# Cross attention rebuilt from folded, query-major scores to paired heads with transposed scores

## The edit

Heads are worked two at a time (a pair, 8 in a batch). For each pair the audio keys and values are projected; scores are formed with keys on the partitions and queries along the free axis. The two heads of a pair use the two halves of the array: its rows in the scores, its columns in the sum over values. ACT copies the scores to SBUF, DVE reduces them over tiles, the array transposes what is left, DVE finishes the maximum, the array spreads it over partitions into PSUM, DVE subtracts it, ACT takes the exponential in place. POOL adds the tiles for the denominator, the array sums them over partitions, and ACT inverts. Fills (projections and small work) are placed in each pair's step through two PSUM banks; the previous pair's sum over values is issued after the present pair's scores, across the border of a batch too. The folding of the weights is gone.

```diff
-                def score(n, i):
...
-                    tile, keys = slice(t * P, (t + 1) * P), slice(512 * i, 512 * i + CHUNK[i])
-                    for j, (q, k_part) in enumerate(((qh, cTh), (qh, cTl), (ql, cTh))):
-                        mm = nc.tensor.matmul(ring[k % RING][:, 0:CHUNK[i]], q[:, h % 2, tile],
-                                              k_part[:, keys], start=(j == 0), stop=(j == 2))
...
+SG_T = 2
+SGROUPS = AT // SG_T
+FIRST_T = 8
+SLOTS = AT + 1
+PIECES = ((0, FIRST_T), (FIRST_T + 1, SLOTS))
...
+STEP_SCORES, STEP_MAX, STEP_SUB, STEP_EXP, STEP_SUM, STEP_PROB, STEP_ALL_FAR, STEP_FAR = 2, 3, 3, 3, 4, 4, 5, 6
...
+SMALL = {0: [("tq", 1), ("tq", 2), ("tq", 3), ("kt", 0), ("kt", 1), ("s", 0, 0), ("s", 0, 1), ("s", 0, 2), ("s", 0, 3)],
+         1: [("cp", 3), ("out", 0), ("out", 1)],
+         2: [("s", 1, 0), ("s", 1, 1), ("s", 1, 2), ("s", 1, 3)],
+         3: [("vc", 0), ("vc", 1)],
+         6: [("c", 0, 0), ("c", 1, 0), ("cp", 0), ("c", 0, 1), ("c", 1, 1), ("cp", 1), ("xt",)],
+         7: [("ct", 0), ("c", 0, 2), ("ct", 1), ("c", 1, 2), ("ct", 2), ("cp", 2), ("k", 0, 0), ("c", 0, 3), ("k", 0, 1),
+             ("c", 1, 3), ("k", 0, 2), ("tq", 0)]}
+def step_fills(p):
+    keys = [("k", p + 1, i) for i in range(3)] if p + 1 < HP else []
+    return [("v", p, i) for i in range(3)] + keys + SMALL.get(p, [])
+def by_dve(item):
+    return item[0] in ("cp", "out") or (item[0] == "s" and item[1] == 0 and item[2] % 2 == 1)
...
+            def pair_keys(b, item):
+                _, p, i = item
+                if p == 0:
+                    wait_kept(pe, b, ("ct", i))
+                bank = take_bank(b, item)
+                nc.tensor.matmul(bank[:, :], w["ka"][:, p * P:(p + 1) * P], ctxT[:, i * SPAN:(i + 1) * SPAN],
+                                 start=True, stop=True).then_inc(fill_ps, 1)
+            def pair_values(b, item):
+                _, p, i = item
+                bank = take_bank(b, item)
+                for t in range(4):
+                    at = i * SPAN + t * P
+                    mm = nc.tensor.matmul(bank[:, t * P:(t + 1) * P], ctxT[:, at:at + P], w["va"][:, p * P:(p + 1) * P],
+                                          start=True, stop=True)
+                mm.then_inc(fill_ps, 1)
...
+            def scores(b, p):
+                q = b * HP + p
+                if p == 0:
+                    wait_kept(pe, b - 1, ("k", 0, 2), ("tq", 0))
+                else:
+                    wait_kept(pe, b, ("k", p, 2))
+                for g in range(SGROUPS):
+                    wait_past(pe, s_sb, q * SGROUPS + (g - 1))
+                    for i in range(SG_T):
+                        kt = SG_T * g + i
+                        for o in range(2):
+                            rows = slice(CD * o, CD * o + CD)
+                            mm = nc.tensor.matmul(ps_s[g % 2][:, o, i, :], kT[rows, kt * P:(kt + 1) * P], qT[rows, p, :],
                                                   start=True, stop=True)
...
-                def attend(h, half):
...
-                    for kt in range(*HALVES[half]):
-                        m = min(P, AUD - kt * P)
-                        mm = nc.tensor.matmul(ps_u[:, 0:S], cx[0:m, kt, :], pT[0:m, h % 2, kt, :],
+                    mm.then_inc(s_ps, 1)
+            def turn_max(q):
+                pe.wait_ge(maxed, q + 1)
+                wait_past(pe, shifted, q * 4)
+                for o in range(2):
+                    for t in range(TT):
+                        mm = nc.tensor.transpose(ps_m[:, o, t * P:(t + 1) * P], best[:, o, t * P:(t + 1) * P],
+                                                 ident[:, :])
+                mm.then_inc(turned, 1)
+            def spread_max(q):
+                pe.wait_ge(neg_ready, q + 1)
+                for o in range(2):
+                    for t in range(TT):
+                        j = 2 * o + t
+                        mm = nc.tensor.transpose(ps_m[:, o, t * P:(t + 1) * P], negmax[:, j:j + 1].broadcast_to([P, P]),
+                                                 ident[:, :])
+                mm.then_inc(spread, 1)
+            def attend(b, q, p):
+                wait_kept(pe, b, ("v", p, 2))
+                wait_past(pe, normed, q)
+                for kt in range(AT):
+                    if kt in (0, FIRST_T):
+                        pe.wait_ge(exps, 4 * q + (2 if kt == 0 else 4))
+                    for o in range(2):
+                        rows = slice(CD * o, CD * o + CD)
+                        mm = nc.tensor.matmul(ps_u[rows, 0, :], v[:, kt, rows], sT[p % 2][:, o, slot_of(kt), :],
                                               start=(kt == 0), stop=(kt == AT - 1), skip_group_check=True)
...
+                mm.then_inc(u_ps, 1)
+            def denominators(q):
+                pe.wait_ge(totals, q + 1)
+                for o in range(2):
+                    rows = slice(CD * o, CD * o + CD)
+                    mm = nc.tensor.matmul(ps_u[rows, 1, :], ones[:, 0:CD], total[:, o, :], start=True, stop=True,
+                                          skip_group_check=True)
+                mm.then_inc(den_ps, 1)
+            def turn(b):
+                for p in range(HP):
+                    q = b * HP + p
+                    fills = step_fills(p)
+                    scores(b, p)
+                    if is_real(q - 1):
+                        attend(b if p else b - 1, q - 1, (p - 1) % HP)
+                    make(b, *fills[0:2])
+                    turn_max(q)
+                    make(b, fills[2])
+                    spread_max(q)
+                    make(b, *fills[3:])
+                    if is_real(q - 1):
+                        denominators(q - 1)
...
+            def keep_scores(q, p):
+                wait_past(act, den_ps, q - 1)
+                for g in range(SGROUPS):
+                    act.wait_ge(s_ps, q * SGROUPS + (g + 1))
+                    slot = slot_of(SG_T * g)
+                    nc.scalar.activation(sT[p % 2][:, :, slot:slot + SG_T, :], ps_s[g % 2][:, :, :, :], ACT.Copy)\
+                        .then_inc(s_sb, 1)
+            def exponentials(q, p, piece):
+                for o in range(2):
+                    act.wait_ge(shifted, 4 * q + (2 * piece + o + 1))
+                    tiles = sT[p % 2][:, o, :, :]
+                    if piece == 0:
+                        ins = nc.scalar.activation(tiles[:, 0:FIRST_T, :], tiles[:, 0:FIRST_T, :], ACT.Exp)
+                    else:
+                        nc.scalar.activation(tiles[:, FIRST_T + 1:SLOTS - 1, :], tiles[:, FIRST_T + 1:SLOTS - 1, :], ACT.Exp)
+                        ins = nc.scalar.activation(tiles[:, SLOTS - 1, :], tiles[:, SLOTS - 1, :], ACT.Exp, bias=cut[:, 0:1])
+                    ins.then_inc(exps, 1)
+            def invert_denominators(q):
+                act.wait_ge(den_ps, q + 1)
+                nc.scalar.activation(rden[:, :], ps_u[:, 1, :], ACT.Ln).then_inc(den_ln, 1)
+                act.wait_ge(den_ln, q + 1)
+                nc.scalar.activation(rden[:, :], rden[:, :], ACT.Exp, scale=-1.0).then_inc(den_inv, 1)
...
+            def turn(b):
+                own.restart()
+                for p in range(HP):
+                    q = b * HP + p
+                    fills = step_fills(p)
+                    keep_scores(q, p)
+                    keep(b, *fills[0:6])
+                    exponentials(q, p, 0)
+                    keep(b, *fills[6:])
+                    if is_real(q - 1):
+                        invert_denominators(q - 1)
+                    exponentials(q, p, 1)
+                    if p == 1 and is_real(q - HP):
+                        ln_inverse_std(b - 1)
+                    if p == STEP_EXP:
+                        act.wait_ge(ti_sub, b + 1)
+                        nc.scalar.activation(sti[:, :, :, :], sti[:, :, :, :], ACT.Exp).then_inc(ti_exp, 1)
                 own.settle()
...
+            def add_tiles(q, p):
+                tiles = sT[p % 2]
+                hold_past(pool, totals, q)
+                pool.wait_ge(exps, 4 * q + 2)
+                for n, (a, d) in enumerate(((0, 2), (4, None), (6, None), (9, None), (11, None))):
+                    if n == 3:
+                        pool.wait_ge(exps, 4 * q + 4)
+                    if n:
+                        pool.wait_ge(parted, 5 * q + n)
+                    left = part[:, :, :, :] if n else tiles[:, :, a:a + 2, :]
+                    d = a if n else d
+                    nc.gpsimd.tensor_tensor(part[:, :, :, :], left, tiles[:, :, d:d + 2, :], ALU.add).then_inc(parted, 1)
+                pool.wait_ge(parted, 5 * q + 5)
+                hold_past(pool, den_ps, q)
+                nc.gpsimd.tensor_tensor(total[:, :, :], part[:, :, 0, :], part[:, :, 1, :], ALU.add).then_inc(totals, 1)
...
+            def maxima(q, p):
+                tiles = sT[p % 2]
+                dve.wait_ge(s_sb, q * SGROUPS + FIRST_T // SG_T)
```

(42 more changed lines are left out.)

## What the kernel has to compute

```python
H, D, SCALE = 16, 64, 64 ** -0.5
q = _heads(x @ Wq)
ctx_a = context[:, TEXT + IMG:]                      # 1508 rows
...                                                  # text stream with relative positions
def stream(W_k, W_v, ctx):
    kh = _heads(ctx @ W_k)
    vh = _heads(ctx @ W_v)
    a = jax.nn.softmax(jnp.einsum('bihd,bjhd->bhij', q, kh) * SCALE, axis=-1)
    return jnp.einsum('bhij,bjhd->bihd', a, vh)
out = out + stream(Wk_ip, Wv_ip, ctx_i) * (jnp.tanh(alpha) + 1.0)
out = out + stream(Wk_ap, Wv_ap, ctx_a) * (jnp.tanh(beta) + 1.0)
return out.reshape(b, nq, INNER) @ Wo + bo
```

## Baseline

| what | value |
|---|---|
| time, median of 3 | 7524.31 us (7522.45 to 7527.09) |
| profiled execution | 7531.09 us, its span 7529.4 us |
| PE busy | 6024.1 us, 80% |
| PE weight loads (PEld) | 4916.5 us, 65% |
| DVE busy | 4783.9 us, 64% |
| ACT busy | 2796.8 us, 37% |
| POOL busy | 874.0 us, 12% |

### Its profile

The page is one execution under the profiler, slowest core; times in us unless marked ns, Lnnn a source line. Parts: engine busy times, 40 slices in busy tenths (PEclk is TensorE's granted clock), DMA queues, the critical chain, the costliest instruction groups (busy, mean ns, idle before and its releaser), DMA issues. The chain is left out here.

```text
span 7529.4 us, 105075 instructions
## 1 busy us (share of the span) xinstructions
PE 6024.1 (80%) x34026; PEld 4916.5 (65%) x34026; DVE 4783.9 (64%) x8642; ACT 2796.8 (37%) x7299; POOL 874.0 (12%) x343
## 2 busy tenths in 40 slices
PE   6777899767000169999999999999999999997798
PEld 3443788656000158877877887787788778886576
DVE  7889444436989747766766676677667666764212
ACT  5555444311000024444444444444444444442234
POOL 4444000000007500000000000000000000000000
PEclk8888999878555589999999999999999999998899
DMA  0000000020000010000000000000000000000000
GB/s 15 8 8 7 19 8 10 27 80 0 0 0 2 9 60 18 24 19 12 18 19 22 14 18 20 12 18 24 19 12 18 20 16 20 18 14 17 11 8 14
DMA packets 255517, 128.53 MB, mean 17 GB/s; under 512 B 143402, under 2 KB 247874, under 8 KB 252738
## 3 DMA queue, kind: packets, MB, share of 16 engines
q1 hardware_dynamic: 255041, 122.57, 5.9%
HBM read 71.81 MB, written 50.72 MB: 16 GB/s over the span
## 5 line engine op out<-in xcount | busy, mean ns | idle before, releaser
L2160 PE MATMUL cross_ps_u<-cross_pT,cross_cx 128*128 128x256 f32 (+1 forms) x6144 | 1416.3, 380 | 0.5 <-ACT cross_uT L2281 0.5
L2380 DVE COPY cross_pT<-cross_fill 128x512 f32<-128x512 f32 x1024 | 704.8, 688 | 837.1 <-PE cross_fill L2089 791.8
L2160 PEld LDWEIGHTS cross_ps_u<-cross_pT,cross_cx 128*128 128x128 f32 (+1 forms) x6144 | 1139.0, 190 | 147.2 <-ACT cross_uT L2281 0.9
L2403 DVE TENSOR_REDUCE cross_max<-cross_ring 128x1 f32<-128x512 f32 (+1 forms) x1536 | 1037.1, 679 | 266.0 <-PE cross_ring L2075 258.3
L2310 ACT ACTIVATE cross_prob<-cross_ring,cross_negmax 128x512 f32<-128x512 f32 (+1 forms) x1536 | 1025.7, 676 | 484.6 <-DVE cross_negmax L2406 484.2
L2089 PE MATMUL cross_fill<-const_ident,cross_prob 128*128 128x128 f32 (+1 forms) x6144 | 940.5, 275 | 133.9 <-ACT cross_prob L2310 83.1
L2089 PEld LDWEIGHTS cross_fill<-const_ident,cross_prob 128*128 128x128 f32 (+1 forms) x6144 | 731.7, 140 | 370.4 <-issue 123.2
L2075 PE MATMUL cross_ring<-cross_cTh,cross_qh 128*128 128x512 f32 (+1 forms) x1536 | 738.7, 481 | 38.6 <-issue 29.3
L1696 PE MATMUL dout_ps<-dout_w,delta_o 128*128 x512 | 63.0, 287 | 792.1 <-DMA dout_w<-in_delta_out_dram 782.5
L2281 ACT ACTIVATE cross_pT<-cross_fill 128x384 f32<-128x384 f32 (+1 forms) x1024 | 337.1, 382 | 904.3 <-PE cross_fill L2089 903.0
L2075 PE MATMUL cross_ring<-cross_cTh,cross_ql 128*128 128x512 f32 (+1 forms) x1536 | 607.8, 396 | 0.0
(11 more groups left out here) (385 smaller groups left out, 10352.4 us busy)
## 6 DMA issues: line engine op xcount, KB each, us to landing
skew_rel_dram<-cross_ext SPq DMA_DIRECT2D x16, 1632.0 KB, 5.3
cross_cs<-in_ctx_dram SPq DMA_DIRECT2D x16, 704.0 KB
cross_rel<-skew_rel_dram SPq DMA_DIRECT2D x16, 616.0 KB, 5.1
skew_prob_dram<-cross_pcat SPq DMA_DIRECT2D x16, 616.0 KB, 5.4
ffn_w<-in_ffn_w_dram SPq DMA_DIRECT2D x32, 256.0 KB, 2.8
experts_w<-in_moe_w_dram SPq DMA_DIRECT2D x16, 256.0 KB, 3.0
dproj_wpad<-in_delta_w_dram SPq DMA_DIRECT2D x1, 3000.0 KB, 10.9
cross_pcat<-skew_prob_dram SPq DMA_DIRECT2D x16, 152.0 KB, 3.5
```

Of the source, the lines that this page charges most:

```text
L2160: mm = nc.tensor.matmul(ps_u[:, 0:S], cx[0:m, kt, :], pT[0:m, h % 2, kt, :], start=(kt == 0), stop=(kt == AT - 1), skip_group_check=True)
L2380: return nc.vector.tensor_copy(dst, src)
L2403: own.count(nc.vector.tensor_reduce(max3[:, n % 2, i:i + 1], ring[k % RING][:, 0:CHUNK[i]], AX, ALU.max))
```

## A guess before measuring

The array bounded cross attention before; now a chain within each pair would. Steps summed to 254 us a batch, 262 with hand-overs, 265 with imperfect overlap: 90 us more over 16 batches, less about 15 for folding, 7600 us (7150 to 8150).

## On the chip

Slower: a run takes 8.3% more time than it did.

The changed kernel takes 8154.39 us (median of 4 runs, 8141.85 to 8161.92) beside 7525.7 us before in the same comparison: a ratio of 1.0833, 95% interval 1.0814 to 1.0852. It is slower by some 629 us. The profiled execution has a span of 8140.1 us.

A forecast was written before the change was run, and what follows sets the result against it.

The forecast's parts named there:

- The step that failed: Start of each pair's step: scores, sum over values and two projections take 13 us before the maximum is transposed.
- DVE's reductions: Maximum over a pair's scores on DVE: 6656 elements cost 7.2 us.
- its allowance for imperfect overlap: Batch of the cross attention: imperfect overlap of the array's halves raises 262 us to 265.
- Transposing and spreading the maximum: In each pair's step, after scores, sum over values and two projections: 2.5 us.
- The chain: Within each pair: busy shares fall, and ACT cannot copy the next pair's scores until this pair's exponentials are done.
- The two halves of the array: Scores and value sums, 48 matmul instructions each a pair: 11.1 us each one after another, 5.6 side by side.
- The small work: In steps 0, 1, 2, 6 and 7, with ACT waits and step 3's text softmax: lengthens them to about 30 to 36 us.
- The rivals: Follow-up theories: POOL's simultaneous additions slow the reductions; or the array is still the limit, clock 0.99 to 0.84. No chances given.

## Looking back

### Why the prediction named the right side and missed the size

**The main cause.** The changed kernel is 629 us slower (8154.4 against 7525.7 us) because DVE's two maximum reductions of each pair of heads read SBUF with the elements of one maximum 256 elements apart. They cost 7.39 + 4.52 = 11.9 us a pair and lie on a chain that runs through every one of the 128 steps: in each, the array waits for the maximum, 465.7 us in all. With them reading the same number of elements in memory order (the maximum is then one over other queries) and nothing else changed, they cost 4.42 + 2.82 = 7.2 us and the kernel takes 7510 us, 0.9982 of the time before (0.9972 to 0.9992).

**The step that failed.** The forecast of 7600 us (range 7150 to 8150, passed by 4 us; slower with a chance of 0.55) added up a step from pieces. The first was 13 us in which the array forms the scores, the sum over values and two projections, before it transposes the maximum. DVE's reductions were priced at 7.2 us and had no term of their own in that sum: they were taken to end within those 13. The price came from a reduction of 2464 elements in 2.71 us that had its reduced axis innermost in memory: 1.1 ns an element. The same operation across tiles took 1.8 ns an element, and so the maximum came after the array's work. From ACT's first copy of a pair's scores to the transposition it took 17.3 us on average over 104 pairs, with the reductions in memory order 13.1. In that kernel the array waited 4.2 us for a maximum in all 128 steps together, in place of 465.7.

A batch was forecast at 265 us and measured at 298.7. In memory order it measured 258.8 us, close to the 262 of the forecast's sum before its allowance for imperfect overlap. The 4.7 us that the reductions lose in a pair are 37 of the 39.9 us between the two.

A smaller term was missed too. Transposing and spreading the maximum was put at 2.5 us. The prices came from the kernel before, where the array's granted clock averaged 0.99 in this stage, and no term allowed for a lower clock. It took 3.3 us on average, and 2.1 in memory order, where the array had not waited before it.

The Trainium skill, page "SBUF — State Buffer", section "Door 1: The DMA port swizzle", says that SBUF has lines of 16 bytes and that an access which crosses to a new one pays a penalty, so that the free distance is four float32 elements. The trace agrees for distances of 8, 256 and 272 elements, where 4096 elements took 7.1 to 7.7 us in place of 4.42; no run tried a distance of 2 to 7.

**The chain, right.** The forecast said that busy shares would fall and that a pair's work would be a chain through PE, ACT and DVE. With half of the array's sum over values left out nothing was gained (8171 us): the array waited 781 us for the maximum in place of 466. The array's work did shrink, as these windows of 13 batches show, of the kernel before, the changed one, and the one that reduces in memory order:

```profile
3014.00:6386.00 3372.00, 3224.62 (x18605) 2722.84 (x18604) 2248.85 (x4602) 1450.07 (x3991) 236.00 (x117) 0.99 0.07 18
...
3001.00:6886.00 3885.00, 2806.90 (x17771) 1968.51 (x17771) 2384.82 (x1249) 1928.00 (x2628) 1590.96 (x702) 0.85 0.06 15
...
2967.00:6331.00 3364.00, 2619.85 (x17771) 1806.30 (x17771) 1920.93 (x1249) 1923.80 (x2627) 1592.57 (x702) 0.87 0.07 18
```

PE's busy time per batch was 3224.6 / 13 = 248 us before and, in memory order, 2619.9 / 13 = 201.5 us, but the batch stayed at 259 us. What would have to become shorter there was not tested. One of its waits is new: once a batch the array waits some 6 us for POOL's sum of the tiles (105.6 us in all, 2.6 in the changed kernel).

**The two halves of the array, right for one product of two.** They were forecast at half the time of one after the other. An instruction of the sum over values, on the column halves, took 113 ns where it had taken 232. One of the scores, on the row halves, held the array for 156 ns on average, 7.5 us a pair in place of 5.6. In one step without small work among its fills, 16 of them took 2.00 us (125 ns each) at a granted clock of 1.00, and 24 took 4.34 us (181 ns each) in a stretch at 0.74, so the row halves overlap as well, and the lower clock is part of the difference. The Trainium skill, page "TensorEngine Tiling (Array Packing)", section "Theoretical Speedup", gives up to twofold for a dimension of 64 or less. The trace agrees for the sum over values, in float32 (113 against 232 ns).

**The small work, nearly right.** The forecast lengths of the eight steps were 36, 30, 30, 36, 26, 26, 35 and 35 us, plus 1 us each. With reductions in memory order one batch showed 42.3, 28.4, 29.3, 34.4, 26.2, 27.8, 36.5 and 34.2. Only the first is off by more than 3 us: it was 5 us longer, and the others together 8 us shorter, so the sum came out closer than its pieces. In the first step the program hands nine small results between ACT, DVE and the array through two banks; what that costs was not measured by itself.

**The rivals.** POOL's additions run beside the reductions but don't slow them: with four of five left out they took 7.35 and 4.52 us, and the kernel 8142 us. The granted clock of the array did fall, from 0.99 to 0.85 over the stage, but with reductions in memory order it was still 0.87 and the loss was gone; and taking array work away gained nothing.

### What to carry to other kernels

Price a reduction by the order in which it reads as well as by its number of elements: take the row of one with the same distance between neighbours, or measure it alone. When a layout is turned round so that one engine saves its transposes, look at which engine now reads across it, and whether that engine sits on the chain. Here no engine was busy for more than some 72% of the stage, and the wait that ended last in each step set the time, not the busiest engine. The kernel in memory order took its maxima over other queries; whether one with the right maxima can have the short reductions, for instance by copies of ACT that lay the scores of a query side by side, was not tried.

### What was not expected of the hardware

Here a wait cost the array more than its length. In one step of the changed kernel it stood idle for 3.9 us before the maximum came. These are windows of that step (length, busy PE, PEld, DVE, ACT, POOL, granted PE clock, DMA share, GB/s), and the value projection that follows the wait, in the changed kernel and then in the one that reduces in memory order:

```profile
4709.30:4713.20 3.90, 0.04 (x1) 0.04 (x1) 3.73 (x1) 0.60 (x1) 3.74 (x3) 1.00 0.00 0
4713.20:4716.50 3.30, 3.30 (x17) 3.30 (x18) 0.69 (x1) 0.60 (x1) 3.22 (x2) 0.56 0.00 0
...
4726.70:4733.30 6.60, 5.37 (x32) 3.88 (x32) 1.05 (x1) 4.85 (x6) 6.44 (x3) 0.74 0.00 0
```

```profile
4713.71 1.91 PE L2054 MATMUL cross_fill<-cross_w_va,cross_ctxT 128*128 128x128 f32 x8
...
4704.38 1.06 PE L2054 MATMUL cross_fill<-cross_w_va,cross_ctxT 128*128 128x128 f32 x8
```

In the 3.3 us after the idle stretch the granted clock averaged 0.56, most of it at the lower of its two levels, 1.2 in place of 2.4 GHz. The last window, which begins in a second wait of the array, for ACT (5.4 us), averages 0.74. The eight matmul instructions of a value projection took 1.91 us after the wait, and 1.06 us in the same place of the kernel in memory order, where the array had not waited. The transposition of the maximum and what follows it, up to the subtraction, lie on the chain: 3.3 us in place of 2.1 on average over 104 pairs. That is 1.2 us a step besides the reductions themselves.

Two additions of DVE in the text part, 1232 elements with both operands in SBUF, took 2.14 and 3.58 us in the changed kernel, and 1.44 and 1.43 us both before and with four of POOL's five additions left out. The lines are those of the changed kernel, then those with the additions left out:

```profile
L2497 DVE TENSOR_TENSOR cross_sti<-cross_sti,cross_near 128x1232 f32<-128x1232 f32 x15 | 53.8, 3584 | 0.0
...
L2496 DVE TENSOR_TENSOR cross_sti<-cross_sti,cross_skew 128x1232 f32<-128x1232 f32 x15 | 32.1, 2137 | 47.7 <-ACT cross_sti L2311 47.7
```

```profile
L2490 DVE TENSOR_TENSOR cross_sti<-cross_sti,cross_skew 128x1232 f32<-128x1232 f32 x15 | 21.6, 1442 | 42.2 <-ACT cross_sti L2311 42.2
L2491 DVE TENSOR_TENSOR cross_sti<-cross_sti,cross_near 128x1232 f32<-128x1232 f32 x15 | 21.5, 1434 | 0.0
```

The Trainium skill, page "SBUF — State Buffer", section "Who interferes with whom", says that a DVE instruction with two inputs in SBUF contends with a GpSimd instruction that reads SBUF, over a pair of ports that one of them holds at a time. These two additions agree with it. At 2.85 us once a batch that is at most 46 us of DVE's time in the whole.
